# Alpha columns in PSUM, weight maxima spread by TensorE, and rows of h made by 64 tokens

**Profile.** How to read it: one execution, slowest core, us unless ns; L and a number is a source line. 1 busy time by engine, 2 the same in 40 slices (tenths; PEclk the granted TensorE clock), 3 DMA queues, 4 the chain that set the end, 5 groups by cost and what they waited for, 6 DMA issues and landing times.

```text
span 1509.1 us, 39860 instructions
## 1 busy us (share of the span) xinstructions
PE 1286.4 (85%) x15482; PEld 870.5 (58%) x15482; DVE 1054.9 (70%) x1734; ACT 719.1 (48%) x2794; POOL 219.4 (15%) x442
## 2 busy tenths in 40 slices
PE   2367723689999999999999999999999999999975
PEld 2245623566666666666666666666666666666632
DVE  6779946667777777777777777777777777777642
ACT  3142326455555555555555555555555555555520
POOL 2366600011111111111111111111111111111000
PEclk9978866799999999999999999999999999999988
DMA  5148833145555555555555555555555555555431
GB/s 193 41 110 211 209 98 101 27 85 106 106 107 106 106 106 106 106 106 106 106 106 106 106 106 106 106 106 106 106 106 106 106 106 106 106 106 108 94 80 49
DMA packets 339131, 161.25 MB, mean 107 GB/s; under 512 B 303504, under 2 KB 322064, under 8 KB 338976
## 3 DMA queue, kind: packets, MB, share of 16 engines
q1 hardware_dynamic: 338976, 158.84, 50.0%
HBM read 49.75 MB, written 33.55 MB: 55 GB/s over the span
## 4 chain that ended last, share of the span: by engine, by line
DVE 23%; PE 20%; ACT 18%; DMA 12%; SPq 12%; issue 10%; POOL 4%; DVEq 0%; POOLq 0%; ACTq 0%
ACT arena L760 14%; DMA arena<-arena 12%; PE ps L524 10%; PE ps L511 8%; SPq L413 8%; DVE arena L1130 4%; DVE arena L1139 2%; DVE arena L982 2%; DVE stage L1182 2%; POOL arena L827 2%; POOL arena L825 2%; DVE arena L1175 2%; SPq L390 1%; ACT stage L776 1%; SPq L364 1%
## 5 line engine op out<-in xcount | busy, mean ns | idle before, releaser
L524 PE MATMUL ps<-arena,wqkv_s 128*128 128x128 f16 x6144 | 360.2, 221 | 0.0
L760 ACT ACTIVATE arena<-arena 128x64 f32<-128x64 f32 x1024 | 339.8, 333 | 39.7 <-DVE arena L1139 39.7
L524 PEld LDWEIGHTS ps<-arena,wqkv_s 128*128 128x128 f16 x6144 | 354.3, 99 | 0.6
L511 PE MATMUL ps<-wo_s,arena 128*128 128x512 f16 x1536 | 336.7, 379 | 1.9 <-DVE arena L1042 1.9
L511 PEld LDWEIGHTS ps<-wo_s,arena 128*128 128x128 f16 x1536 | 150.2, 98 | 183.1 <-issue 2.1
L511 PE MATMUL ps<-wb_s,arena 128*128 128x512 f16 x768 | 173.0, 382 | 29.2 <-DMA arena<-arena 29.2
L847 POOL TENSOR_SCALAR arena<-arena 128x1 f32<-128x1 f32 x64 | 37.5, 587 | 1075.8 <-DVE arena L1216 897.7
L760 ACT ACTIVATION_READ_ACCUMULATOR arena<-arena 128x1 f32 x1024 | 191.4, 187 | 0.0
L511 PE MATMUL ps<-wa_s,arena 128*128 128x512 f16 x768 | 178.6, 383 | 0.0
L694 ACT ACTIVATE arena<-ps 128x512 f16<-128x512 f32 x128 | 76.4, 597 | 212.4 <-PE ps L524 185.2
L1042 DVE TENSOR_TENSOR arena<-ps,arena 128x512 f16<-128x512 f32 x128 | 85.2, 686 | 115.4 <-ACT arena L694 115.3
(11 more groups left out here) (152 smaller groups left out, 1454.7 us busy)
## 6 DMA issues: line engine op xcount, KB each, us to landing
arena<-h_rows SPq DMA_DIRECT2D x64, 512.0 KB, 4.4
h_rows<-arena SPq DMA_DIRECT2D x64, 256.0 KB, 4.2
out_rows<-arena SPq DMA_DIRECT2D x32, 512.0 KB, 3.5
stage<-in_L_attn_Wqkv SPq DMA_DIRECT2D x1, 4352.0 KB, 13.5
stage<-in_L_attn_Wo SPq DMA_DIRECT2D x8, 512.0 KB, 5.8
arena<-in_x SPq DMA_DIRECT2D x16, 128.0 KB, 4.4
wb_s<-in_L_ffn_A_w SPq DMA_DIRECT2D x1, 2048.0 KB, 18.5
stage<-in_L_ffn_B_w SPq DMA_DIRECT2D x1, 2048.0 KB, 8.2
```

What stands on the lines that cost most here:

```text
L511: mm = pe.matmul(dst, xt[:, s, k, :], w[:, ws, k, cols], start=(k == 0 and n == 0), stop=(k == ktiles - 1 and n == 2))
L524: mm = pe.matmul(bank[BANK_OF[user]][:, (m % 4) * P:(m % 4 + 1) * P], wqkv_s[:, ws, k, m * P:(m + 1) * P], x1T[:, s, k, :], start=(k == 0 ...
L760: ins = act.activation(v, v, ACT.Exp, bias=nmax[:, h:h + 1], accum_out=ssum[:, h:h + 1])
```

**Timings so far.**

| what | number |
|---|---|
| median of 3 runs | 1509.45 us |
| the profiled execution's own time, and its span | 1510.9 us, 1509.1 us |
| granted TensorE clock, mean of the span | 0.953 |
| busy: TensorE, VectorE, ScalarE, GpSimd | 85%, 70%, 48%, 15% |
| VectorE busy in 100 to 120, 120 to 140, 140 to 160 us | 20.00 us each |
| TensorE busy in the same three stretches | 15.57, 15.79, 14.73 us |
| granted clock in the same three stretches | 0.76, 0.85, 0.84 |
| first product of chunk 0 on VectorE starts | 53.29 us |
| DMA of the last rows of h in the chain | 192.47 us, 6.01 us long |

**Reference program.**

```python
def tok(A_abslog, A_phase, C, L):               # h: [64 sequences, 64 heads -> tokens, 1024]
    A = exp(A_abslog + 1j * A_phase); dtA = log(A)
    Cc = (C[..., 0] + 1j * C[..., 1]) * (A - 1.0) / dtA
    K = exp(dtA[:, :, None] * arange(L))
    return 2.0 * einsum('chn,hnl->chl', Cc, K).real

h = tok(A_abslog, A_phase, x, 1024)
h = h + attention(layernorm(h), Wqkv, Wo)       # 32 heads of 32, one shared k and v, ALiBi, causal
h = h + experts(layernorm(h), A_w, B_w, Wq_w, keys)   # 64 experts of rank 8, top 16, softmax gates
```

**Patch.** Alpha is written once to four PSUM banks and read from there by the r products; the remaining columns stay in SBUF. The contraction makes 64 tokens (in the columns of half the array) in place of 128, two rows of h side by side, into two PSUM banks by turns, and each row is stored as 64 runs of 4 KB in place of runs of 1 KB. A weight's maximum over the partitions is spread by a matmul with the identity, which VectorE then reduces; GpSimd's reduction is gone in all five places. The exponent product moves from GpSimd to VectorE, Wqkv's maximum is taken in one piece before the first chunk, and the router's product is copied to SBUF.

```diff
-            k_v = h_dram.rearrange("(c h) (qh ql r) -> ql c h qh r", h=SEQ, ql=2, r=RW_)
+            k_v = h_dram.rearrange("(c h) t -> h c t", h=SEQ)
-                wait(sp, krow_ready, HC * (n + 1))
-                src = krow[b].rearrange("p (h q r) -> p h q r", h=HC, q=2)
-                for ql in range(2):
-                    for qh in range(2):
-                        sp.dma_start(k_v[ql, :, bass.ds(n * HC, HC), qh, :],
-                                     src[ql * BATCH:(ql + 1) * BATCH, :, qh, :]).then_inc(k_stored[b], 16)
+                for s in range(2):
+                    wait(sp, krow_ready, HC * n + 2 * s + 2)
+                    for j in range(2):
+                        apart(sp)
+                        sp.dma_start(k_v[bass.ds(n * HC + 2 * s + j, 1)].rearrange("h c t -> (h c) t"),
+                                     krow[b][j * BATCH:(j + 1) * BATCH, s * HID:(s + 1) * HID]).then_inc(k_stored[b], 16)
...
+            def spread_max(w, to):
+
+                pe.wait_ge(wmax, w + 1)
+                pe.matmul(to, scales[:, w, 0:1].broadcast_to([P, P]), eye, start=True, stop=True).then_inc(wmax_spread, 1)
...
-                for h in range(HC):
-                    wait(pe, krow_ready, HC * (n - 1) + h + 1)
-                    for q in range(2):
-                        mm = pe.matmul(ps[:, 4 + h, q * RW_:(q + 1) * RW_],
-                                       d_full[b][:, h * DW_ + q * P:h * DW_ + (q + 1) * P],
-                                       r_full[b][:, h * RW_:(h + 1) * RW_], start=True, stop=True)
-                    mm.then_inc(k_ready, 1)
+                for s in range(2):
+                    for e in range(2):
+                        wait(pe, krow_ready, HC * n + 2 * s + e - 1)
+                        for q in (2 * e, 2 * e + 1):
+                            for j in range(2):
+                                h = 2 * s + j
+                                mm = pe.matmul(k_bank[e][j * 64:(j + 1) * 64, (q % 2) * RW_:(q % 2 + 1) * RW_],
+                                               d_full[b][:, h * DW_ + q * BATCH:h * DW_ + (q + 1) * BATCH],
+                                               r_full[b][:, h * RW_:(h + 1) * RW_], start=True, stop=True)
+                        mm.then_inc(k_ready, 1)
...
+            spread_max(RW, ps[:, 2, 0:P])
+            pe.wait_ge(router_out, 1)
+            spread_max(QW, ps[:, 3, 0:P])
+            pe.wait_ge(wscale, QW + 1)
             chunk_contract(0, 0)
             chunk_turn(2, 1, 0)
+            spread_max(AW, bank["sc3"][:, 0:P])
...
+                    if isinstance(i, int) and i == 0:
+                        spread_max(OW, bank["sc3"][:, 0:P])
+                    if preparing:
+                        take_bank(pe, "s_3", i)
+                        spread_max(BW, bank["sc3"][:, 0:P])
...
+                if isinstance(i, int) and i == 0:
+                    pe.wait_ge(wscale, OW + 1)
...
             act.activation(keysT_s[:, :], ps[0:RDIM, 2, 0:NE], cp).then_inc(keys_Ts, 1)
+            act.wait_ge(router_filled, 1)
+            act.activation(router, ps[:, 3, :], cp).then_inc(router_out, 1)
             act.wait_ge(exponent_ready, 1)
             act.activation(etab, etab, ACT.Exp).then_inc(exp_done, 1)
...
-                for h in range(HC):
-                    wait(act, k_ready, HC * n + h + 1)
-                    act.activation(krow[b][:, h * HALF:(h + 1) * HALF], ps[:, 4 + h, :], cp).then_inc(krow_ready, 1)
+                for u in range(HC):
+                    wait(act, k_ready, HC * n + u + 1)
+                    act.activation(krow[b][:, u * HALF:(u + 1) * HALF], k_bank[u % 2], cp).then_inc(krow_ready, 1)
...
-            pool.wait_ge(poles_copied, 2)
-            pool.wait_ge(tab_in, 16)
-            pool.tensor_tensor(etab, aT.unsqueeze(2).broadcast_to([P, SEQ, TK]),
-                               times[:, 0, :].unsqueeze(1).broadcast_to([P, SEQ, TK]),
-                               ALU.mult).then_inc(exponent_ready, 1)
-
-            def scale_of_all(w):
-
-                pool.wait_ge(wmax, w + 1)
-                pool.partition_all_reduce(scales[:, w, 1:2], scales[:, w, 0:1], P, RMAX).then_inc(wmax_all, 1)
-
-            scale_of_all(RW)
             pool.tensor_tensor(t0, re, aT, ALU.mult)
                 chunk(b, b)
-            scale_of_all(QW)
-            scale_of_all(AW)
-                if isinstance(i, int) and i == -1:
-                    scale_of_all(OW)
-                if isinstance(i, int) and i == 0:
-                    scale_of_all(BW)
...
+            dve.wait_ge(tab_in, 16)
+            dve.tensor_tensor(etab, aT.unsqueeze(2).broadcast_to([P, SEQ, TK]),
+                              times[:, 0, :].unsqueeze(1).broadcast_to([P, SEQ, TK]),
+                              ALU.mult).then_inc(exponent_ready, 1)
             wrap(phT, phT, g4[:, 3, :])
...
+            def weight_scale(w, spread):
+
+                dve.wait_ge(wmax_spread, w + 1)
+                link(dve.tensor_reduce(scales[:, w, 1:2], spread, AX, ALU.max))
                 link(dve.tensor_scalar(scales[:, w, 1:2], scales[:, w, 1:2], 1e-30, None, ALU.max))
...
-            dve.wait_ge(wqkv_in, 16)
-            wqkv_cut = KT // 2 * QKV
-            dve.tensor_reduce(scales[:, QW, 1:2], stage[:, 0:wqkv_cut], AX, ALU.max, apply_absolute_value=True)
-            dve.wait_ge(router_filled, 1)
-            weight_max(RW, ps[:, 3, :])
+            dve.wait_ge(router_out, 1)
+            weight_max(RW, router)
...
+            dve.wait_ge(wqkv_in, 16)
+            weight_max(QW, stage[:, :])
+
             dve.wait_ge(pole_read, 2)
-            link(dve.tensor_tensor(vtab[0], vtab[0], etab, ALU.mult))
-            weight_scale(RW)
-            link(dve.tensor_tensor(vtab[1], vtab[1], etab, ALU.mult))
+            rest = slice(NA, TK)
+            for v in range(2):
+                dve.tensor_tensor(alpha[v], vtab[v][:, :, A_COLS], etab[:, :, A_COLS], ALU.mult)
+                link(dve.tensor_tensor(vtab[v][:, :, rest], vtab[v][:, :, rest], etab[:, :, rest], ALU.mult))
+            weight_scale(RW, ps[:, 2, 0:P])
+            weight_scale(QW, ps[:, 3, 0:P])
 
             dve.wait_ge(g_ready, 2)
...
-            dve.wait_ge(router_hi, 1)
-            dve.scalar_tensor_tensor(wr_s[:, 1, :, :].rearrange("p k e -> p (k e)"), ps[:, 3, :], scales[:, RW, 4:5],
-                                     wr_s[:, 0, :, :].rearrange("p k e -> p (k e)"),
-                                     ALU.mult, ALU.subtract).then_inc(router_lo, 1)
...
-                    alpha = vtab[v][:, hs, A_COLS].unsqueeze(3).broadcast_to([P, HC, NA, NB])
-                    beta = vtab[v][:, hs, B_COLS].unsqueeze(2).broadcast_to([P, HC, NA, NB])
-                    return dve.tensor_tensor(dst.rearrange("p (h a b) -> p h a b", h=HC, a=NA), alpha, beta, ALU.mult)
+                    a = alpha[v][:, hs, :].unsqueeze(3).broadcast_to([P, HC, NA, NB])
+                    b = vtab[v][:, hs, B_COLS].unsqueeze(2).broadcast_to([P, HC, NA, NB])
+                    return dve.tensor_tensor(dst.rearrange("p (h a b) -> p h a b", h=HC, a=NA), a, b, ALU.mult)
...
             for b in range(2):
                 chunk(b, b)
-            link(dve.tensor_reduce(scales[:, QW, 2:3], stage[:, wqkv_cut:KT * QKV], AX, ALU.max,
-                                   apply_absolute_value=True))
-            dve.tensor_tensor(scales[:, QW, 0:1], scales[:, QW, 1:2], scales[:, QW, 2:3], ALU.max).then_inc(wmax, 1)
+            dve.wait_ge(router_hi, 1)
+            dve.scalar_tensor_tensor(wr_s[:, 1, :, :].rearrange("p k e -> p (k e)"), router, scales[:, RW, 4:5],
+                                     wr_s[:, 0, :, :].rearrange("p k e -> p (k e)"),
+                                     ALU.mult, ALU.subtract).then_inc(router_lo, 1)
+
             chunk(2, 0)
-            weight_scale(QW)
             chunk(3, 1)
...
-            weight_scale(AW)
+            weight_scale(AW, bank["sc3"][:, 0:P])
...
-                    weight_scale(BW)
+                    weight_scale(BW, bank["sc3"][:, 0:P])
...
-                    weight_scale(OW)
+                    weight_scale(OW, bank["sc3"][:, 0:P])
```

More of the change, by code:

```diff
@@ L29 @@
 AX = mybir.AxisListType.X
-RMAX = bass.bass_isa.ReduceOp.max
 P = 128
@@ L167, in vit_layer @@
         krow = [take(HC * HALF) for _ in range(2)]
+        router = take(KT * NE)
         wq_s = krow[1][0:RDIM, 0:HID]
@@ L208, in vit_layer @@
         bank = {name: ps[:, n, :] for n, name in enumerate(BANKS)}
+        k_bank = [ps[:, 2 + e, :] for e in range(2)]
+        alpha = [ps[:, 4 + 2 * v:6 + 2 * v, :].rearrange("p b (h k) -> p (b h) k", k=NA) for v in range(2)]
         full = {b: sem(f"{b}_full") for b in BANKS}
@@ L238, in vit_layer @@
         wmax = sem("wmax")
-        wmax_all = sem("wmax_all")
+        wmax_spread = sem("wmax_spread")
         wscale = sem("wscale")
@@ L242, in vit_layer @@
         wo_hi, wo_lo = sem("wo_hi"), sem("wo_lo")
```

(9 more changed lines are left out.)

**Predicted.** Until h's store lands at 198 us, making 16 chunks of h was taken as the bound, with TensorE pacing after the change. Gains 38 + 2 + 7.3 + 3 - 1 = 49 us gave 1460 us, 8 times in 10 between 1443 and 1482.

**After the run.** Change in run time: +1.1%.

The kernel with the change takes 1525.49 us (median of 4 runs, 1520.98 to 1527.67) against 1508.9 for the kernel before (median of 4 runs): the ratio is 1.0106, with a 95% interval of 1.0082 to 1.013. It is slower by 16.6 us, where 1460 us were forecast. The profiled execution took 1524.87 us, its span is 1522.9 us.

A forecast was written before the change was run, and what follows sets the result against it.

The forecast's parts named there:

- the gains ahead of the tiles: Before the steady tiles: 38 us from making h, 2, 7.3 and 3 more, less 1 for B's spreading; 49 us.
- the steady tiles don't change: Loop of the steady tiles: its time was claimed to stay the same, so no gain or loss was counted.
- The strongest way to slower: Contraction: 32-bit column halves do not overlap, 16 x 11 us of TensorE, about 1535 us; chance of slower 0.05.
- Chunk 0: Start of making h: chunk 0 begins at about 44 us in place of 53, its contraction at 51.
- The last contraction: End of making h: the last contraction ends at 152 us in place of 190, 38 us earlier.
- the chunk of 6.3 us: Making of h: TensorE sets the pace, contraction 4.8 and turning about 1.3, with gaps 6.3 us a chunk.
- 2 for the last store: Last store of h: two issues in place of four give 2 us more.
- 7.3 and 3 for the two waits for a reciprocal root: Reciprocal roots: the 7.3 us before the first go; of the next wait some 3 us remain as gain.
- the contraction's 4.8 us: Making of h, TensorE: 76.9 / 16 = 4.8 us a chunk, with no growth from doubled half-width matmuls.
- Alpha in PSUM: Making of h, VectorE: r products take about 1.2 us in place of 2.25, like d products reading PSUM.
- what the rows showed: Each spreading on GpSimd costs 5.9 us before and 7.0 behind besides its own 0.4; 13 us go before chunk 0.

**Why the prediction was wrong.**

- **The step that failed.** The forecast of 1460 us summed the gains ahead of the tiles to 49 us and then held that the steady tiles don't change, since no line of them does. They lost about 72 us, and this is the main cause of the result. The change puts 213 instructions more on TensorE ahead of the loop of the steady tiles and so shifts the loop's top in the blocks of 256 instructions (16 KB) in which a queue brings them: the top came to lie 25 instructions (2 on registers, 12 weight loads, 11 matmuls) before a block's end. On each of the 12 returns to the top these 25 ran, and then TensorE waited 3.1 to 4.9 us (46.5 in all) for the next block. Part of the matmuls behind ran at the lower clock of 1.2 GHz (granted clock 0.75 behind one stall of 4.80 us): the 96 of the product for q took 6.49 to 7.97 us in place of 5.52, 21.3 us over 12 returns. Together that is 67.8 of the 72 us; where the other 4 went is not known.
- **How this was shown.** Empty instructions, which only raise a semaphore that nobody waits for, were put on TensorE ahead of the loop. With 43 of them, which complete a shift of 256, and all of the change kept, the kernel took 1448.18 us: TensorE's waits for nothing shown fell from 47.7 to 0.6 us and 77.3 us came back. With 213 of them and nothing of the change the old kernel went from 1508.69 to 1590.44 us and stalled after the same 11 matmuls (7.2 of the 81.8 us are the empty instructions' own delay). With 160 of them and the change the kernel took 1475.74 us (one run); the stall moved behind 35 matmuls of the next product, 121 instructions from the top, and was 1.55 us on the mean, since more work stood ahead of the block's end to cover the fetch; 25 - 160 + 256 = 121, which also shows that a block holds 256 instructions. Start and rhythm of the tiles are thereby ruled out, and so is the number of blocks that the loop touches.
- **Why the old kernel had none of it.** Its top lay 213 instructions earlier, so 238 instructions stood between the top and the next block's end: the product for k and v (0.87 us) and nearly all of the product for q (5.52 us), about 6 us of work. In the stalled kernel the matmuls went on 3.63 to 5.36 us after the first one behind the jump, 4.37 on the mean, so that work covered the fetch. The fetch itself was no earlier in the old kernel: the instruction packet landed 1.8 to 3.7 us after that matmul, where in the stalled kernel it was 2.2 to 4.1.
- **The notes on it.** The Trainium skill, "Runtime: NRT & Kernel Launch", section "Instruction fetch mechanics", warns that a taken branch breaks sequential prefetch and, where the target's block is not held, waits for that block to be fetched. The trace agrees that the jump is what costs, but has the long wait one block later: ahead of the first matmul behind the jump TensorE waited 0.44 us at most (1.70 in the old kernel with 213 empty instructions), and behind the 25th instruction 3.1 to 4.9. An instruction packet landed 1.7 us before that first matmul on each return; whether it held the target's block the trace does not say.
- **The strongest way to slower that the forecast named was not it.** It feared that 32-bit matmuls in the two column halves would not overlap and the contraction would double. The 32 half-width matmuls of a chunk took 3.72 us at a granted clock of 1.00, and the 16 full ones before had taken 3.70 at 1.00 and 5.30 at 0.69: the halves overlapped fully.
- **The gains were right in kind and too small in size.** Forecast were 49 us ahead of the tiles; without the stalls the kernel gained 60.5 (1508.69 to 1448.18), and in the trace of the kernel after the exponentials of step 0 came 58.2 us earlier. Chunk 0 started at 43.02 us (forecast 44, before 53.29). The last contraction ended at 143.66 us (forecast 152, before 189.66), 46 us earlier and not 38: the mis-sized term is the chunk of 6.3 us, which measured (143.66 - 50.26) / 16 = 5.84. The 12.2 us of the 58.2 that came behind the last contraction are what the forecast's terms for that part add up to (2 for the last store, 7.3 and 3 for the two waits for a reciprocal root); apart from the 7.3 they were not measured one by one. The forecast let TensorE set the pace of the chunks and took the contraction's 4.8 us over unchanged, but this was a mean at granted clocks that were 0.76 to 0.85 from 100 to 160 us; in the denser loop the clock was 1.00 from 80 to 140 us and the contraction about 3.7 us. From about 88 to 119 us, for six chunks, VectorE and not TensorE then set the pace: two r and two d products and a slice of Wqkv, 2.34 + 2.34 + 1.41 us less small overlaps, 5.87 a chunk. GpSimd's sums were nearly as long: from 100 to 120 us VectorE was busy for 20.00 us, GpSimd for 19.57 and TensorE for 15.86.
- **Alpha in PSUM did what was argued.** The r products went from 2.25 to 1.22 us; with alpha back in SBUF, all else equal, they took 2.25 again, the last contraction ended 22.4 us later, and the kernel took 28.9 us more (one run against a median of five). The Trainium skill, "SBUF — State Buffer", section "Who interferes with whom", states that a VectorE instruction with two SBUF inputs contends with a GpSimd instruction that reads SBUF and that one with at most one SBUF input, outside the modes that use two ports, does not. The numbers agree.
- **GpSimd's reductions cost what the rows showed.** The 13 us between two of its steps ahead of chunk 0 and the 7.3 us ahead of the first reciprocal root of the tiles are both gone. Chunk 0 came 10.3 us earlier and not 13, since VectorE took over the exponent product and Wqkv's whole maximum ahead of it, as forecast.
- **What stays open.** The next block's packet started 1.3 to 3.0 us after the first matmul behind the jump, and TensorE went on 1.2 to 1.6 us after it had landed. Of what these times consist, and how far the transfers that ran then (DMA share 1.12 in the stretch of one stall) lengthened them, was not tried.

**What to carry to other kernels.**

A change ahead of a long loop can slow the loop without touching it, by moving its top in the stream of instructions. When a stage that was not edited gets slower once per pass, look at the timeline around the loop's top for a wait with no releaser at a fixed count of instructions, and shift the top with a few dozen empty instructions in a stretch where the engine waits anyway, before judging the change itself. Here that turned 1.1% slower (1525.49 us) into 4.1% faster (1448.18 us).

**What the runs showed of the hardware that was not expected.**

- TensorE could go on with the next block of instructions 4.37 us on the mean (3.5 to 5.4) after the first matmul behind the loop's backward jump, in the kernel with the change as it stands and in that with 160 empty instructions alike. The wait is what is left of that when the instructions up to the block's end have run: 3.1 to 4.9 us with 25 ahead, 1.55 on the mean with 121, none with 238.
- Such a stall can cost more than itself: behind 4.80 us of standing still the clock over the next matmuls was 0.75, behind 1.52 us it was 1.00. All 12 stalls of 3.1 us and more slowed the 96 matmuls of the product for q, from 5.52 to 6.49 us or more; of the 12 stalls of 0.69 to 2.61 us only one (2.36 us) slowed the matmuls behind it (61 took 5.19 us, the others 3.57).
- Empty semaphore instructions on TensorE are not free: TensorE stood still for 34.78 us with 213 of them in the old kernel and for 26.87 with 160 in the new one, which gives an estimate of 0.15 us each (7.91 us for 53). The 213 outlasted a wait of 25 us and delayed the tiles by 7.2 us.
